# Layer norms by sums and squares with a centred operand for layer 1, and the norm row by a block transpose and two DMAs

**Profiler page.** The page is one execution under the profiler, slowest core; times in us unless marked ns, Lnnn a source line. Parts: engine busy times, 40 slices in busy tenths (PEclk is TensorE's granted clock), DMA queues, the critical chain, the costliest instruction groups (busy, mean ns, idle before and its releaser), DMA issues.

```text
span 1200.0 us, 20652 instructions
## 1 busy us (share of the span) xinstructions
PE 1182.4 (99%) x6178; PEld 1006.4 (84%) x6178; DVE 1088.8 (91%) x2981; ACT 703.0 (59%) x1450; POOL 740.4 (62%) x1568
## 2 busy tenths in 40 slices
PE   9999999999999999999999999999999999999995
PEld 8888888888888888888888888888888888888873
DVE  5489999999999999999999999999999999999986
ACT  6556556656556566556556556566556565556553
POOL 2456566566566666666665666665666665656656
PEclk9999999999999999999999999999999999999997
DMA  7112223222222222232232223222222222222111
GB/s 232 60 55 95 81 88 97 89 87 90 80 90 96 88 90 92 76 97 98 80 97 88 73 96 97 84 93 88 78 90 98 88 89 88 82 87 97 56 60 61
DMA packets 58142, 106.51 MB, mean 89 GB/s; under 512 B 6576, under 2 KB 6704, under 8 KB 58032
## 3 DMA queue, kind: packets, MB, share of 16 engines
q1 hardware_dynamic: 58032, 105.21, 26.9%
HBM read 71.63 MB, written 33.55 MB: 88 GB/s over the span
## 4 chain that ended last, share of the span: by engine, by line
PE 94%; POOL 2%; DMA 2%; issue 1%; DVE 1%; ACT 0%; SPq 0%; POOLq 0%; DVEq 0%
PE v_ps L376 29%; PE hu_ps L362 19%; PE s_ps L416 15%; PE hu_ps L366 12%; PE kv_ps L405 7%; PE l_ps L431 7%; PE s_ps L396 2%; PE s_ps L442 1%; PE s_ps L447 1%; DMA xt<-xt_dram 1%; DMA work<-w_grav_dram 1%; POOL rstd L1010 0%; POOL x L1017 0%; PE s_ps L350 0%; POOL rstd L1002 0%
## 5 line engine op out<-in xcount | busy, mean ns | idle before, releaser
L376 PE MATMUL v_ps<-vo_w,ht 128*128 128x512 f32 x1512 | 378.2, 399 | 0.0
L376 PEld LDWEIGHTS v_ps<-vo_w,ht 128*128 128x128 f32 x1512 | 274.7, 188 | 53.6
L362 PE MATMUL hu_ps<-ht,u_hi 128*128 128x512 f32 x1016 | 274.4, 392 | 0.0
L362 PEld LDWEIGHTS hu_ps<-ht,u_hi 128*128 128x128 f32 x1016 | 182.9, 189 | 31.3
L416 PEld LDWEIGHTS s_ps<-hu,ht 128*128 128x128 f32 x1512 | 198.0, 191 | 9.8
L416 PE MATMUL s_ps<-hu,ht 128*128 128x256 f32 x1512 | 201.0, 283 | 0.0
L581 ACT ACTIVATE hu<-hu_ps 128x512 fp32r<-128x512 f32 x248 | 148.0, 597 | 79.1 <-PE hu_ps L366 79.1
L366 PE MATMUL hu_ps<-ht,u_lo 128*128 128x512 f32 x635 | 186.1, 390 | 0.0
L964 POOL TENSOR_SCALAR var_eps<-moments 128x2 f32<-128x2 f32 (+1 forms) x122 | 28.0, 230 | 252.3 <-DVE moments L772 252.3
L680 DVE TENSOR_TENSOR hu<-hu_ps,hu 128x512 fp32r<-128x512 f32 x254 | 170.6, 672 | 3.5 <-ACT hu L557 3.1
L930 POOL TENSOR_TENSOR ht<-xt,ht 128x512 fp32r<-128x512 f32 x128 | 169.7, 1338 | 3.6 <-DVE hu L680 3.6
(11 more groups left out here) (168 smaller groups left out, 2021.3 us busy)
## 6 DMA issues: line engine op xcount, KB each, us to landing
xt<-xt_dram SPq DMA_DIRECT2D x128, 256.0 KB, 3.0
xn<-x_dram SPq DMA_DIRECT2D x128, 256.0 KB, 2.8
out_dram<-rows SPq DMA_DIRECT2D x128, 256.0 KB, 2.0
xt<-w_lang_dram SPq DMA_DIRECT2D x4, 256.0 KB, 3.7
work<-w_grav_dram SPq DMA_DIRECT2D x1, 1024.0 KB, 8.0
xn<-w_v_dram SPq DMA_DIRECT2D x1, 1024.0 KB, 10.2
rows<-w_ot_dram SPq DMA_DIRECT2D x1, 1024.0 KB, 12.4
bias<-bias_dram SPq DMA_DIRECT2D x1, 256.0 KB, 9.7
```

The lines of the kernel that those rows point to most:

```text
L362: pe.matmul(ps[:, :], u_hi[:, kind, d, c, :], ht[:, 0, (m // C) % 2, d, :, :], start=(d == 0), stop=False)
L376: mm = pe.matmul(v_bank(m)[:, :], ht[:, a, (m // GROUP) % 2, c, m % GROUP, :], vo_w[:, b, c, :], start=(c == 0 and (a, b) == VALUE_PASSES[0]),
```

**Timings so far.**

| what | value |
|---|---|
| time, median of 3 runs | 1201.24 us (1200.83 to 1201.73) |
| the profiled execution's own time | 1201.82 us |
| its span in the trace | 1200.0 us |
| TensorE (PE) busy | 1182.4 us, 99% |
| VectorE (DVE) busy | 1088.8 us, 91% |
| GpSimd (POOL) busy | 740.4 us, 62% |
| ScalarE (ACT) busy | 703.0 us, 59% |
| mean granted TensorE clock | 0.993 of full |

**Task.**

```python
z_l = einsum('bnd,ed->bne', h, W_lang); z_g = einsum('bnd,ed->bne', h, W_grav); v = einsum('bnd,ed->bne', h, W_V)
zn  = z_l / maximum(norm(z_l, axis=-1), EPS)
A_l = maximum(einsum('bnd,bmd->bnm', zn, zn), 0) * not_eye
d2  = maximum(sq + swapaxes(sq, -1, -2) - 2 * einsum('bnd,bmd->bnm', z_g, z_g), 0)   # sq = |z_g|^2
A_g = exp(-d2 / (2 * sigma**2)) * not_eye
K_l = row_stochastic(A_l * adj); K_g = row_stochastic(A_g * adj)     # rows divided by their sums
K   = w_l * K_l + (1 - w_l) * K_g
out0 = einsum('bne,de->bnd', einsum('bnm,bmd->bnd', K, v), W_O)
x1 = layernorm(x + out0)
x2 = layernorm(x1 + einsum('bnf,nm->bmf', x1, adj * adj) + bias)
```

**Change tried.** For the graphs that the main loop handles, the layer norms no longer use BATCH_NORM_STATS and BATCH_NORM_AGGREGATE. The additions on DVE (`add_x`, `add_bias`) also give the row sums, POOL makes the negative means of them, and ACT squares the centred rows with a sum along the row. Layer 1 takes the centred but unscaled rows as its operand (`centred_high` on ACT, `centred_low` on DVE), and the factor 1/deviation goes into a scaled copy `w1s` of the 128x128 weight (high part on ACT, low part on DVE). The doubling of the low halves (`double_lo`) moves from ACT to DVE, and one reciprocal (`invert`) from POOL's power to DVE.

The norm row of graph m is no longer transposed by PE. DVE transposes it in blocks of 32, one DMA writes the four pieces to a DRAM scratch, and a second one reads the row back to all 128 partitions; `l_edges_by_row` uses it one turn later, so the first half of the K chain of a graph moves into the next turn. The orders of all engines' queues are rearranged accordingly. The core of the diff:

```diff
+        LN1, LN2 = range(END - 2), range(END - 3)
...
             for m in range(B + 4):
-                load_ahead(m)
+                if m < END:
+                    sp.wait_ge(block_turned, m + 1)
+                    sp.dma_start(norm_dram[m % 2], norm_turned[0:P:32, m % 2, :]).then_inc(norm_out, 16)
+                if m < END:
+                    sp.wait_ge(norm_out, 16 * (m + 1))
+                    if m >= 2:
+                        sp.wait_ge(edges_l, m - 1)
+                    sp.dma_start(norm_cols[:, m % 2, :], norm_dram[m % 2].rearrange("c n -> (c n)").partition_broadcast(P)).then_inc(norm_in, 16)
                 if m >= 4:
                     sp.wait_ge(y_set, m - 3)
                     sp.dma_start(out_d[m - 4], y[:, m % 2, :]).then_inc(y_free[m % 2], 16)
+                load_ahead(m)
...
             def aggregate(g):
+                weight = w1
                 pe.wait_ge(x1_lo, g + 1)
+                if g < END - 2:
+                    weight = w1s
+                    pe.wait_ge(w1s_lo, g + 1)
                 if g >= 1:
                     pe.wait_ge(res2_set, g)
                 for a, b in PASSES:
-                    mm = pe.matmul(l1_ps[:, :], w1[:, a, :], x1[:, b, g % 2, :],
+                    mm = pe.matmul(l1_ps[:, :], weight[:, a, :], x1[:, b, g % 2, :],
                                    start=(a, b) == PASSES[0], stop=(a, b) == PASSES[-1])
                 mm.then_inc(l1_mm, 1)
...
-                turn_onto(s[:, P:2 * P], down_tile(g)[:, :])
+                down = turn_onto(s[:, P:2 * P], down_tile(g)[:, :])
+                if g < END:
+                    down.then_inc(turned, 1)
+                    return
                 pe.wait_ge(norm_set, g + 1)
                 pe.transpose(s[:, 2 * P:3 * P], inv_norm[:, g % 2:g % 2 + 1].broadcast_to([P, P]),
                              ident[:, :]).then_inc(turned, 1)
...
             def distance_exp(g):
                 if g >= END:
                     act.wait_ge(edges_g, g)
-                act.wait_ge(edges_l, g + 1)
+                    act.wait_ge(edges_l, g + 1)
+                else:
+                    act.wait_ge(turned, g + 1)
                 act.wait_ge(bias_set, g + 1)
                 act.activation(gauss[:, :], s_bank(g)[:, P:2 * P], ACT.Exp, scale=inv_s2,
                                bias=exp_bias[:, g % 2:g % 2 + 1]).then_inc(gauss_exp, 1)
 
             def x1_high(g):
-                act.wait_ge(x1_set, g + 1)
+                act.wait_ge(x1_set, g - END + 3)
                 act.activation(x1[:, 0, g % 2, :], x1f[:, :], ACT.Copy).then_inc(x1_hi, 1)
+
+            def centred_high(g):
+                act.wait_ge(mean1_set, g + 1)
+                act.activation(x1[:, 0, g % 2, :], res1[:, :], ACT.Identity,
+                               bias=neg_mean[:, g % 2, 0:1]).then_inc(x1_hi, 1)
+
+            def square_1(g):
+                if g >= 2:
+                    act.wait_ge(square2_set, g - 1)
+                act.activation(x1f[:, :], res1[:, :], ACT.Square, bias=neg_mean[:, g % 2, 0:1],
+                               accum_out=squares[:, g % 2, 0:1]).then_inc(square1_set, 1)
+
+            def square_2(g):
+                act.wait_ge(mean2_set, g + 1)
+                act.wait_ge(square1_set, g + 2)
+                act.activation(x1f[:, :], res2[:, g % 2, :], ACT.Square, bias=neg_mean[:, (g + 1) % 2, 1:2],
+                               accum_out=squares[:, (g + 1) % 2, 1:2]).then_inc(square2_set, 1)
+
+            def w1s_high(g):
+                act.wait_ge(rstd_set, g + 1)
+                act.activation(w1s[:, 0, :], w1f[:, 1, :], ACT.Copy, scale=rstd[:, g % 2, 0:1]).then_inc(w1s_hi, 1)
...
+                if m - 2 in LN1:
+                    centred_high(m - 2)
                 p_copy(m)
                 v_high(m)
+                if m - 2 in LN1:
+                    square_1(m - 2)
                 hu_high(m, 0)
                 lower(m)
                 if m >= 4:
                     y_out(m - 4)
-                for q in twice(m):
-                    double_lo(q)
-                split_next(m, 0)
                 hu_high(m, 1)
                 if m >= 1:
                     kt_high(m - 1)
+                if m - 3 in LN2:
+                    square_2(m - 3)
+                distance_exp(m)
+                split_next(m, 0)
                 split_next(m, 1)
-                distance_exp(m)
+                if m - 2 in LN1:
+                    w1s_high(m - 2)
                 split_next(m, 2)
                 split_next(m, 3)
-                if m >= 2:
-                    x1_high(m - 2)
...
             def add_bias(g):
                 dve.wait_ge(l1_mm, g + 1)
+                if g in LN2:
+                    dve.scalar_tensor_tensor(res2[:, g % 2, :], l1_ps[:, :], 1.0, bias[:, :], ALU.mult, ALU.add,
+                                             accum_out=sums[:, (g + 1) % 2, 1:2]).then_inc(res2_set, 1)
+                    return
...
+            def turn_norm(g):
+                dve.wait_ge(norm_set, g + 1)
+                if g >= 2:
+                    dve.wait_ge(norm_out, 16 * (g - 1))
+                dve.transpose(norm_turned[:, g % 2, :], inv_norm[:, g % 2:g % 2 + 1].broadcast_to([P, 32])).then_inc(block_turned, 1)
+
+            def invert(g):
+                dve.wait_ge(deg_floor, g + 1)
+                dve.reciprocal(recip[:, g % 2, :], floored[:, g % 2, :]).then_inc(deg_recip, 1)
+
+            def l_edges_by_row(g):
+                dve.wait_ge(norm_in, 16 * (g + 1))
+                dve.tensor_tensor(norm_cols[:, g % 2, :], norm_cols[:, g % 2, :], mask[:, :], ALU.mult).then_inc(over_norm, 1)
+                dve.wait_ge(over_norm, g + 1)
+                dve.wait_ge(gauss_exp, g + 1)
+                dve.scalar_tensor_tensor(edges[:, g % 2, 0, :], s_bank(g)[:, 0:P], 0.0, norm_cols[:, g % 2, :],
+                                         ALU.max, ALU.mult, accum_out=degree[:, g % 2, 0:1]).then_inc(edges_l, 1)
...
             def add_x(g):
                 dve.wait_ge(kv_mm, g + 1)
-                if g >= 1:
-                    dve.wait_ge(x1_set, g)
+                if g - 1 in LN1:
+                    dve.wait_ge(x1_lo, g)
+                    dve.wait_ge(square1_set, g)
+                elif g >= 1:
+                    dve.wait_ge(x1_set, g - END + 2)
                 dve.wait_ge(xn_in[g % GROUP], 16 * (g // GROUP + 1))
+                if g in LN1:
+                    dve.scalar_tensor_tensor(res1[:, :], kv_ps[:, :], 1.0, xn[:, g % GROUP, :], ALU.mult, ALU.add,
+                                             accum_out=sums[:, g % 2, 0:1]).then_inc(res1_set, 1)
+                    return
                 dve.tensor_tensor(res1[:, :], kv_ps[:, :], xn[:, g % GROUP, :], ALU.add).then_inc(res1_set, 1)
+
+            def centred_low(g):
+                dve.wait_ge(x1_hi, g + 1)
+                dve.scalar_tensor_tensor(x1[:, 1, g % 2, :], res1[:, :], neg_mean[:, g % 2, 0:1],
+                                         x1[:, 0, g % 2, :].bitcast(F32), ALU.add, ALU.subtract).then_inc(x1_lo, 1)
+
+            def w1s_low(g):
+                dve.wait_ge(w1s_hi, g + 1)
+                dve.scalar_tensor_tensor(w1s[:, 1, :], w1f[:, 1, :], rstd[:, g % 2, 0:1],
+                                         w1s[:, 0, :].bitcast(F32), ALU.mult, ALU.subtract).then_inc(w1s_lo, 1)
+
+            def double_lo(m):
+                _, (_, lo) = raw_chunk(m)
+                dve.wait_ge(ht_lo, m + 1)
+                dve.tensor_scalar(lo, lo.bitcast(F32), 2.0, None, ALU.mult).then_inc(ht_two, 1)
...
             for m in range(END):
+                if m >= 2:
+                    add_x(m - 2)
+                if m >= 1:
+                    l_edges_by_row(m - 1)
                 diagonals(m)
                 if m >= 1:
+                    invert(m - 1)
+                if m - 2 in LN1:
+                    centred_low(m - 2)
+                if m >= 1:
                     k_mix(m - 1)
+                    k_full(m - 1)
+                turn_norm(m)
                 v_low(m)
-                if m >= 1:
-                    k_full(m - 1)
                 if m >= 3:
                     add_bias(m - 3)
-                if m >= 2:
-                    mean_1(m - 2)
                 hu_low(m, 0)
-                if m >= 3:
-                    mean_2(m - 3)
-                norm_row(m)
                 if m >= 1:
                     kt_low(m - 1)
-                l_edges(m)
                 hu_low(m, 1)
-                if m >= 2:
-                    normal_1(m - 2)
                 g_edges(m)
-                if m >= 1:
-                    add_x(m - 1)
-                if m >= 2:
-                    x1_low(m - 2)
-                if m >= 1:
-                    spread_1(m - 1)
-
+                for q in twice(m):
+                    double_lo(q)
+                if m - 2 in LN1:
+                    w1s_low(m - 2)
...
+            def negate_mean_1(g):
```

(164 more changed lines are left out.)

**Predicted.** PE, busy for 99% of the span, was taken to bound the main loop: 1201.2 - 13.6 = 1187.6 us, with 1.5 us added for turns with late means, so 1189 us was predicted, range 1185 to 1211.

**Outcome.** The edit cost 5.7% of the run time.

The changed kernel takes 1269.52 us (median of 4 runs, 1269.11 to 1269.96) against 1201.4 us: 1.0568 times as long, with a 95% interval of 1.0549 to 1.0586. It is 68 us slower, where 12 us faster was forecast.

A forecast was written before the change was run, and what follows sets the result against it.

The forecast's parts named there:

- the transpose that PE no longer does: Main loop on PE: the norm row's transpose, 0.11 us a turn, goes; 124 turns save 13.6 us.
- The room of v_low: DVE's new order: v_low ends near 613.7, against 613.99 when PE wants it; 0.3 us of room, 2.1 before.
- The turn with two splits: Turns where POOL splits two chunks and gives the mean late: less room for v_low; 1.5 us added for such turns.
- The two transfers: Norm row, two transfers in a row at 2.0 us: there 4.5 us after the block transpose, just before use.
- The rival it named: Loop from add_x through v_low, values, mix: 0.25 us over PE's work, 0.14 us more a turn, 1219 us; slower 0.24.

**Why the prediction was wrong.**

**The main cause.** The change makes each turn's `add_x` (DVE's residual addition) depend on the `add_x` of the turn before through a row of small operations on POOL, ACT and DVE. The row has two branches: one ends in `v_low` (the low part of the values, which PE's next product waits for), the other in `w1s` (the scaled weight, made on DVE right ahead of `add_x`). A turn so lasts 9.11 to 9.16 us in three turns of four and 10.54 us in the fourth, where POOL splits two chunks of the input, while PE's work of a turn is 8.86 us. Over PE's work, 31 such fours lose 26 us in the three turns and 52 us in the fourth; PE's shorter work gives back 13 us, which leaves 65 of the 68 us. Two moves that shorten this loop, the coefficient product from POOL to DVE and the second split behind the second mean, bring the time from 1269.5 to 1195.2 us, with the norm row's new way and the new layer norms left as they are.

**What PE gains: right in kind, a little less in size.** The prediction took 0.11 us a turn for the transpose that PE no longer does. Where nothing holds PE up its turn is mostly 8.83 to 8.89 us, against 8.96 before. With both moves the kernel is 5.7 us faster than before and not 13.6: the turn with two splits still takes 8.97 us, so that four turns take 35.57 us on average against 35.86 before, about 9 us in all, and the first turns and the way out of the loop take back 1.8 us of this.

**The room of v_low: mis-sized.** The prediction had `v_low` end 4.85 us after the start of `add_x`, with 0.3 us of room before PE wants it. It ended 5.31 us after, and PE waited for it in all 124 turns (57.8 us by its weight loads). What grew most on this way is POOL's coefficient product, which the change puts ahead of the norm: 198 ns before, 617 ns after, with the same shape and type (the norm's two steps grew by 0.08 and 0.10 us). The product ran beside DVE's `centred_low`, and with `centred_low` alone put elsewhere in DVE's order it took 197 ns again, and the kernel 1236.5 us. The Trainium skill, on its page SBUF — State Buffer, section Who interferes with whom, states that "A DVE instruction with two SBUF inputs contends with a GpSimd instruction that reads SBUF". `centred_low` has both its inputs in SBUF, and these runs agree (617 ns beside it, 197 ns away from it). Counting instructions by their lengths before the change was not enough: their neighbours changed.

**The turn with two splits: seen and priced far too low.** The prediction allowed 1.5 us in the whole run, without a working, for turns in which two splits make POOL late; in sum these turns last 52 us longer than PE's work. It names only that the mean comes late there. The splits stand ahead of the mean of the second layer norm, and from there a chain of square, deviation, power and `w1s` ends on DVE right ahead of `add_x`. So `add_x` begins 2.35 us after the mix (PE's product with K, which `add_x` reads), where 0.89 us do in a turn without a split. With the second split moved behind that mean the kernel took 1239.0 us in one run, 30.5 less. This chain through `w1s` was not in the prediction at all. It binds in the turns with one split too once the other branch is shorter: with the norm row transposed by PE again they still took 9.17 us, and `add_x` began 1.63 us after the mix; in the turn without a split it began 0.88 us after it, and that turn took 8.96 us.

**The two transfers: right in sum, by luck in the parts.** The prediction took 2.0 us for each of the norm row's two transfers and had the row there 4.5 us after the block transpose, just in time. The second transfer was issued 1.8 us after the transpose began and landed a median of 2.9 us after its issue, so 4.7 us; DVE waited for it once, for 2.1 us.

**The rival it named: the right kind of cause, too small and with steps missing.** The prediction's way to a slower kernel was a loop from `add_x` over the diagonals to `v_low`, 0.25 us over PE's work, and 1219 us; it gave 0.24 to any slower kernel. Three turns of four are 0.25 to 0.30 over, which fits; but that loop leaves out POOL's product and norm between the diagonals and `v_low`, where the product alone lost 0.42 us, and it leaves out the branch through `w1s`. The fourth turn is 1.68 over and brings the rest.

**Which half costs what.** With the norm row alone put back on PE the kernel took 1248.75 us: by this removal the norm row's new way costs 21 us net of what PE gains, and the new layer norms with the new orders 47 us. The layer norms alone were not put back, and the two halves share the loop over POOL, so the split is not shown from the other side. The amount of work is no cause: DVE lost 192 us of busy time, and ACT, which gained 133 us, is busy for 66% of the span.

**What to carry to other kernels.**

When a change moves work off a full engine and reorders the others, list the loops that lead from an instruction to the same instruction one turn later, across all engines' orders, and add up each one in every kind of turn. Here such loops set the length of the turns, and not the busy shares. A small operation in such a loop is to be priced with the neighbour that it gets on the other engine, not with its length in the kernel before. And a long block of work that nothing needs soon, such as a split, belongs behind the short steps that others wait for.

**What the runs showed of the hardware.**

A POOL product of 128x2 elements took 197 ns or 617 ns, by what DVE ran at that moment: 617 beside `centred_low` (128x512, two inputs in SBUF), 197 with `centred_low` put elsewhere. The next POOL operation moved with it: it began 0.70 us after the product's start in the one case and 0.29 us in the other. The `sq_floor` of 128x1 went from 223 to 640 ns as well when it came into the product's place. It works in both directions: next to a POOL split, `centred_low` itself took 1.20 us instead of 0.73 and the 128x1 mean behind it 0.54 instead of 0.22 us.
